# A graph attention layer on one core: a new order of the first slots and of the last two duos

## The chip, the cores and the metric

The kernel runs on one core of one Trainium2 chip. The metric is the device time of one execution in microseconds (us); lower is better.

## What is computed

The input `x` holds 128 graphs of 128 nodes with 384 features, `adj` a 128 x 128 mask for each graph. All is float32.

```
h = max(layernorm(x), 0)
q, k, v = h @ Wq + bq, h @ Wk + bk, h @ Wv + bv        # 6 heads of 64
probs = softmax(q k^T / 8 + (0 where adj, else -9e15))  # per graph and head
out = x + (probs v) @ Wf + bf
```

## The kernel before

Two graphs make a **duo** (64 duos), four graphs a group whose q and k are made together. Every matrix product is made of three float16 products: an operand is split into an upper part (`_hi`, rounded by ScalarE) and a lower part (`_lo`, the rest, by VectorE or GpSimd), and `split_product` adds hi x hi, hi x lo and lo x hi in PSUM. The weights are scaled by powers of two first, which come from the largest entry of each: VectorE's `largest_of`, a transpose on TensorE (`turn_largest`), `common_power`, a product that spreads the result over the partitions (`spread_power`), and `scales_qk` and `scales_vf`.

One duo passes through this chain: load x (SP), `spread` and `mean_and_variance` (VectorE), `factors` (GpSimd), `norm` and `upper_h` (ScalarE), `lower_h` (GpSimd), a transposing DMA `turn_h` into `ht` (SP); then on TensorE `qk_tile` (nine matmuls of 512 columns; three per slot) and `values` (nine of 384 for each graph), whose results `qk_upper`, `v_upper` (ScalarE) and `qk_lower`, `lower_v` (VectorE) split; scores (`score_products`, 18 pairs of small matmuls per graph), `masked_scores` and `maxima` (VectorE), `exponentials` (ScalarE), `reciprocals` (VectorE), `normalised` (GpSimd), `upper_probs` (ScalarE), `lower_probs` (VectorE), a transposing DMA `turn` into `pt`, `context_products` (TensorE), `upper_context`, `lower_context`, `projection` (TensorE), `residual` (VectorE, which adds x plus the output bias prepared by GpSimd's `biased_x` in `x_res`) and `store`.

All this is written as **slots**: `slot(t, k)` with k = t modulo 4 holds, for each engine, a fixed list of steps for different duos (loads of duo t + 7, statistics of t + 6, norm t + 5, turn t + 4, q and k of t + 2, values of t, softmax of t - 1 and t - 2, projection of t - 4). Slots -7 to 7 are written out, 8 to 55 are a hardware loop, 56 to 61 are written out, and `ending()` holds the rest from duo 62 on. Each engine runs its list in order and waits for semaphores that count up (`wait(pe, masked, 2 * t + 1)`: the first graph of duo t has been masked). The SP queue issues all large DMAs in its own order. PSUM has 8 banks: `ps_s` (4), `ps_qk` (2) and `ps_m` (2). In even slots the scores of four graphs are made, two into `ps_s`, one into `ps_qk` and one into `ps_m`, so that the next use of the last two waits for the mask (`scores_of_group`):

```
score_products(ps_qk, k // 2, slice(2 * NODES, 3 * NODES))
...
score_products(ps_m, k // 2, slice(3 * NODES, 4 * NODES))
```

`output_bias` on TensorE multiplies bv by the float32 `w_raw_f` once; it stands in slot -1.

## Time and profile before

| | us |
|---|---|
| median of 3 runs (941.02 to 945.87) | 942.59 |
| the profiled execution | 939.24 |
| its span, first to last instruction | 937.4 |
| TensorE busy | 898.2 |
| VectorE busy | 766.8 |
| ScalarE busy | 755.4 |
| GpSimd busy | 552.4 |

PE is TensorE's matmuls, PEld its weight loads, DVE VectorE, ACT ScalarE, POOL GpSimd, SPq the issuing of SP's DMAs. Times of rows are in us from the start of the span. An engine's idle time matters only where another engine, in the end TensorE, waits for it.

### The profile page before, as it was taken

The page shows a single profiled execution, that of the slowest core. Times are in us where ns is not written, and L with a number is a line of the kernel's source. Part 1 is how long each engine was busy: PE and PEld are TensorE (multiplying, and loading weights), DVE is VectorE, ACT ScalarE, POOL GpSimd, SP SyncE. Part 2 cuts the span into 40 slices and gives each one's busy share as a digit, 9 for nine tenths or more (in the row PEclk, how much of TensorE's full clock was granted, in tenths as well). Part 3 has the DMA queues.
Part 4 walks back from the last instruction along what each step waited for, and adds up shares of the span by engine and source line. Part 5 has one row for each costly group of instructions (what it writes and reads, how often), then busy time and mean ns, then how long its engine had stood idle before and what let it go on. Part 6 is the DMA issues. An engine that isn't in the chain of part 4 may idle for free.

```text
span 937.4 us, 25570 instructions
## 1 busy us (share of the span) xinstructions
PE 898.2 (96%) x8653; PEld 524.2 (56%) x8653; DVE 766.8 (82%) x1308; ACT 755.4 (81%) x2246; POOL 552.4 (59%) x557
## 2 busy tenths in 40 slices
PE   3988999999999999999999999999999999999985
PEld 1444656555556555565655555655556565556653
DVE  5877888888888888888888888888888888878783
ACT  4678888888888888888888888888888888887782
POOL 4556656665565665565666556566556566643461
PEclk9999999999999999999999999999999999999999
DMA  8447787887677797677788767788766778867367
GB/s 243 108 102 152 144 173 182 186 197 159 158 159 174 173 204 174 147 170 168 176 185 195 161 157 162 168 179 204 170 160 155 173 175 188 191 137 140 96 154 162
DMA packets 375047, 156.18 MB, mean 167 GB/s; under 512 B 324185, under 2 KB 375010, under 8 KB 375010
## 3 DMA queue, kind: packets, MB, share of 16 engines
q1 hardware_dynamic: 374992, 155.70, 73.3%
q8 instruction: 21, 0.34, 0.1%
q14 instruction: 16, 0.13, 0.0%
q10 hardware_dynamic: 18, 0.00, 0.0%
HBM read 54.99 MB, written 25.17 MB: 86 GB/s over the span
## 4 chain that ended last, share of the span: by engine, by line
PE 88%; DMA 4%; DVE 3%; SPq 2%; ACT 1%; issue 1%; POOL 0%; ACTq 0%; DVEq 0%
PE ps_qk L338 38%; PE ps_m L338 37%; PE ps_s L394 7%; PE ps_s L383 3%; DMA pt<-parts 2%; PE ps_qk L383 2%; PE ps_m L383 2%; DMA ht<-h_parts 1%; DMA w_raw_k<-in_L_gnn_Wk 1%; DMA x_res<-in_x 0%; SPq L236 0%; ACT s L708 0%; SPq L212 0%; SPq L221 0%; DVE parts L912 0%
## 5 line engine op out<-in xcount | busy, mean ns | idle before, releaser
L1149 POOL TENSOR_TENSOR s<-s,inv_sums 128x768 f32<-128x768 f32 x122 | 179.3, 1469 | 232.7 <-DVE inv_sums L857 231.2
L604 ACT ACTIVATE s<-s,neg_max 128x128 f32<-128x128 f32 x732 | 282.4, 389 | 4.9 <-DVE neg_max L876 4.9
L338 PE MATMUL ps_m<-w_hi_v,ht 128*128 128x384 f16 x768 | 197.7, 326 | 0.0
L338 PE MATMUL ps_qk<-ht,w_hi_q 128*128 128x512 f16 x576 | 173.0, 382 | 8.8 <-DVE w_lo_q L758 3.4
L338 PE MATMUL ps_qk<-ht,w_hi_k 128*128 128x512 f16 x576 | 171.9, 380 | 0.0
L1141 POOL TENSOR_TENSOR x_res<-x_res,out_bias 128x768 f32<-128x768 f32 x60 | 110.3, 1838 | 59.2 <-DMA x_res<-in_x 59.1
L604 ACT ACTIVATION_READ_ACCUMULATOR s<-s,neg_max 128x1 f32 x732 | 138.2, 189 | 0.0
L338 PE MATMUL ps_m<-w_lo_v,ht 128*128 128x384 f16 x384 | 125.2, 326 | 0.0
L338 PE MATMUL ps_m<-w_hi_f,ct_hi 128*128 128x384 f16 x366 | 119.9, 328 | 3.4 <-DVE ct_lo L1006 2.0
L338 PE MATMUL ps_m<-w_lo_f,ct_hi 128*128 128x384 f16 x366 | 119.9, 328 | 0.0
L338 PE MATMUL ps_m<-w_hi_f,ct_lo 128*128 128x384 f16 x366 | 119.8, 327 | 0.0
L876 DVE TENSOR_REDUCE neg_max<-s 128x6 f32<-128x768 f32 x123 | 115.2, 937 | 0.0
L912 DVE TENSOR_TENSOR parts<-s,parts 128x768 f16<-128x768 f32 x121 | 113.4, 957 | 0.0
L1131 POOL TENSOR_TENSOR h_parts<-h,h_parts 128x768 f16<-128x768 f32 x64 | 105.4, 1646 | 10.3 <-ACT h_parts L645 9.0
L338 PE MATMUL ps_qk<-ht,w_lo_q 128*128 128x512 f16 x288 | 109.9, 382 | 0.0
L338 PE MATMUL ps_qk<-ht,w_lo_k 128*128 128x512 f16 x288 | 109.4, 380 | 0.0
L338 PEld LDWEIGHTS ps_m<-w_hi_v,ht 128*128 128x128 f16 x768 | 75.1, 98 | 53.1
L838 DVE SCALAR_TENSOR_TENSOR y<-ps_m,unscale,x_res 128x384 f32<-128x384 f32 x116 | 69.1, 613 | 40.8 <-PE ps_m L338 37.5
L624 ACT ACTIVATE parts<-s 128x768 f16<-128x768 f32 x121 | 97.7, 831 | 0.0
L634 ACT ACTIVATE h<-x_in,shift,rstd 128x384 f32<-128x384 f32 x128 | 88.7, 696 | 7.1 <-POOL shift L1116 7.1
L338 PEld LDWEIGHTS ps_qk<-ht,w_hi_q 128*128 128x128 f16 x576 | 53.7, 98 | 70.4 <-issue 11.4
L857 DVE RECIPROCAL inv_sums<-sums 128x6 f32<-128x6 f32 x122 | 22.7, 186 | 85.3 <-ACT s L604 85.3
(134 smaller groups left out, 1861.0 us busy)
## 6 DMA issues: line engine op xcount, KB each, us to landing
x_in<-in_x SPq DMA_DIRECT2D x128, 192.0 KB, 2.9
x_res<-in_x SPq DMA_DIRECT2D x128, 192.0 KB, 2.7
out<-y SPq DMA_DIRECT2D x120, 192.0 KB, 2.2
adj_in<-in_adj SPq DMA_DIRECT2D x32, 64.0 KB, 2.2
pt<-parts SPq DMA_TRANSPOSE x128, 3.8
out<-x_res SPq DMA_DIRECT2D x8, 192.0 KB, 2.7
ht<-h_parts SPq DMA_TRANSPOSE x64, 4.0
w_raw_q<-in_L_gnn_Wq SPq DMA_DIRECT2D x1, 576.0 KB, 5.4
```

Of the source, the lines that this page charges most:

```text
L338: last = mm(psum, parts_a[a](i), parts_b[b](i), start=n == 0, stop=n == len(todo) - 1)
L383: last = mm(banks[:, odd, pair * NODES:(pair + 1) * NODES], a[rows, group, pair, cols], b[rows, group, pair, cols], start=n == 0, stop=n == 2)
L394: last = mm(to[rows, at], a[:, ku, i, f:f + HEAD], pt[:, buffer(ku), i, b + odd * PAIRS + pair, :], start=n == 0, stop=n == 2)
L604: last = activation(s[:, buffer(ku), i, hd, :], s[:, buffer(ku), i, hd, :], ACT.Exp, bias=neg_max[:, ku, i, hd:hd + 1], accum_out=sums[:, ...
L624: activation(parts[:, b, i, 0, :], s[:, buffer(ku), i, :, :].rearrange("p h n -> p (h n)"), ACT.Copy).then_inc(parts_hi, 1)
L634: last = activation(h[:, b, :, i, :], x_in[:, r, i, :].rearrange("p (a n) -> p a n", a=KT), ACT.Relu, bias=shift[:, b, i, 1:2], scale=rstd ...
L838: nc.vector.scalar_tensor_tensor(out=y[:, i, :], in0=ps_m[:, i, 0:FEAT], scalar=unscale[:, 1:2], in1=x_res[:, k, i, :], op0=ALU.mult, op1= ...
L876: nc.vector.tensor_reduce(neg_max[:, ku, i, :], s[:, buffer(ku), i, :, :], AX.X, ALU.max, negate=True).then_inc(max_ready, 1)
L912: tt(parts[:, ku % 2, i, 1, :], s[:, buffer(ku), i, :, :].rearrange("p h n -> p (h n)"), parts[:, ku % 2, i, 0, :], ALU.subtract).then_inc ...
L1131: nc.gpsimd.tensor_tensor(h_parts[:, b, 1, :], h[:, b, :, :, :].rearrange("p a g n -> p (a g n)"), h_parts[:, b, 0, :], ALU.subtract).then ...
L1141: nc.gpsimd.tensor_tensor(x_res[:, r, :, :], x_res[:, r, :, :], out_bias[:, :].unsqueeze(1).to_broadcast([128, 2, FEAT]), ALU.add).then_in ...
L1149: nc.gpsimd.tensor_tensor(s[:, buffer(ku), i, :, :], s[:, buffer(ku), i, :, :], inv_sums[:, ku, i, :].unsqueeze(2).to_broadcast([128, HEAD ...
```

## The change

The slots from 3 to 61 keep their steps, but for ScalarE in slot 3, which leaves out two steps already made. Ahead of them and behind them the lists of all engines are written in another order:

- w_raw_f is loaded before w_raw_v, and duo 3's x later; the output bias is made on TensorE in slot -3, ahead of the first q tile, which waits for the lower part of Wq only before its last three products.
- The lower part of Wf is made by GpSimd in two instructions (`low_weight_f`) at the end of slot 1, no longer by VectorE.
- Slot 0 scores duo 0 right after its first tile, and duo 1 at its end, both into `ps_s` (`first_scores`); their softmax follows in slots 0 to 2, each one slot earlier than before. SP transposes duo 0's probabilities in slot 1.
- In the ending the scores of duos 62 and 63 come before projection 58, values of 63 go into `ps_s` later on, contexts and projections change banks; SP puts transposes ahead of stores; GpSimd adds the bias for duos 61 to 63 later; VectorE and ScalarE follow.

The core of the diff:

```diff
                 if static and t < RING:
-                    if t != 1 - TURN:
+                    if t not in (-TURN, 1 - TURN):
                         for i in range(2):
                             load_x(i, h_ready, t + LOAD - RING + 1)
+                    if t == 2 - LOAD:
+                        load_weight("f", Wf)
                     for i in range(2):
                         load_residual(i, v_ps, 2 * t + 2)
                     turn_h()
                     for i in range(2):
-                        store(i, y_ready, 2 * (t - LATE) + 1 + i)
-                        turn(i)
+                        if t == 1:
+                            turn(i, 1)
+                        elif t != 2:
+                            turn(i)
...
                 if static and t == 1 - TURN:
+                    for i in range(2):
+                        load_x(i, h_ready, t + LOAD - RING, 1)
                     load_weight("v", Wv)
-                    load_weight("f", Wf)
                     for i in range(2):
                         load_x(i, h_ready, t + LOAD - RING + 1)
...
                 turn(0, 61)
+                turn(1, 61)
+                turn(0, 62)
                 store(0, 59)
-                turn(1, 61)
+                turn(1, 62)
                 store(1, 59)
                 load_residual(63)
-                turn(0, 62)
                 store(0, 60)
+                turn(0, 63)
                 store(1, 60)
-                turn(1, 62)
-                turn(0, 63)
-                store(0, 61)
                 turn(1, 63)
-                store(1, 61)
-                for u in range(62, DUOS):
+                for u in range(61, DUOS):
                     for i in range(2):
                         store(i, u)
...
-                    if static and t == -AHEAD and i < 2:
-                        wait(pe, w_lo_ready, 1 + i)
+                    first = static and t == -AHEAD and i == 0
+                    if first:
+                        wait(pe, w_hi_ready, 1)
+                    if static and t == -AHEAD and i == 1:
+                        wait(pe, w_lo_ready, 2)
                     wait(pe, qk_out, 3 * (t + AHEAD) + i - 1)
-                    if k % 2 == 1 and i == 0:
+                    if k % 2 == 1 and i == 0 and (not static or t > 1):
                         wait(pe, masked, 2 * t + 1)
...
+                def first_scores(d):
+                    for i in range(2):
+                        wait(pe, masked, 2 * (d - 1) + 1 + i)
+                        score_products(ps_s[:, i, :, :], 0, slice((2 * d + i) * NODES, (2 * d + i + 1) * NODES))
+
                 if static and t == -1:
                     turn_largest(1)
+                    qk_tile(0)
+                    spread_power(1)
                     qk_tile(1)
-                    spread_power(1)
                     qk_tile(2)
-                    output_bias()
                     return
+                if static and t == 0:
+                    qk_tile(0)
+                    wait(pe, qk_out, 6)
+                    wait(pe, ob_ready, 1)
+                    wait(pe, unscale_ready, 3)
+                    first_scores(0)
+                    values(0)
+                    values(1)
+                    qk_tile(1)
+                    qk_tile(2)
+                    first_scores(1)
+                    return
+                qk_tile(0)
                 values(0)
                 values(1)
...
-                value(0, 62)
-                value(1, 62)
-                wait(pe, qk_out, 191)
-                projection(0, 58, ps_qk[:, 0, :])
+                for i in range(2):
+                    wait(pe, y_ready, 2 * 57 + 1 + i)
+                    value_product(ps_m[:, i, 0:FEAT], i, 62 % RING, (v_ps, 1))
                 wait(pe, qk_out, 192)
-                projection(1, 58, ps_qk[:, 1, :])
                 scores(0, 62, ps_s[:, 0, :, :])
                 scores(1, 62, ps_s[:, 1, :, :])
-                value(0, 63)
-                value(1, 63)
-                wait(pe, y_ready, 2 * 58 + 2)
                 scores(0, 63, ps_qk)
                 wait(pe, masked, 2 * 62 + 1)
                 scores(1, 63, ps_s[:, 0, :, :])
                 wait(pe, masked, 2 * 62 + 2)
                 for i in range(2):
                     context(i, 59, ps_s[:, 1, i, :])
+                for i in range(2):
+                    wait(pe, v_ready, 2 * 62 + 1 + i)
+                    projection(i, 58, ps_m[:, i, :])
                 wait(pe, masked, 2 * 63 + 1)
                 for i in range(2):
                     context(i, 60, ps_qk[:, i, :])
-                for i in range(2):
-                    wait(pe, v_ready, 2 * 63 + 1 + i)
+                wait(pe, masked, 2 * 63 + 2)
+                for i in range(2):
+                    value_product(ps_s[:, 0, i, 0:FEAT], i, 63 % RING, (v_ps, 1))
+                for i in range(2):
+                    wait(pe, y_ready, 2 * 58 + 1 + i)
                     projection(i, 59, ps_m[:, i, :])
-                wait(pe, masked, 2 * 63 + 2)
-                for i in range(2):
-                    projection(i, 60, ps_s[:, 0, i, :])
-                for i in range(2):
-                    context(i, 61, ps_s[:, 1, i, :])
+                wait(pe, ct_lo_ready, 61)
+                for i in range(2):
+                    context(i, 61, ps_qk[:, i, :])
+                for i in range(2):
+                    projection(i, 60, ps_s[:, 1, i, :])
+                wait(pe, ct_lo_ready, 62)
+                for i in range(2):
+                    context(i, 62, ps_qk[:, i, :])
                 for i in range(2):
                     wait(pe, y_ready, 2 * 59 + 1 + i)
                     projection(i, 61, ps_m[:, i, :])
                 for i in range(2):
-                    context(i, 62, ps_qk[:, i, :])
-                for i in range(2):
+                    context(i, 63, ps_s[:, 0, i, :])
                     wait(pe, y_ready, 2 * 60 + 1 + i)
-                    projection(i, 62, ps_s[:, 0, i, :])
-                    context(i, 63, ps_s[:, 1, i, :])
-                for i in range(2):
-                    wait(pe, y_ready, 2 * 61 + 1 + i)
+                    projection(i, 62, ps_s[:, 1, i, :])
+                for i in range(2):
                     wait(pe, ct_lo_ready, 64 + i)
-                    projection_product(ps_m[:, i, 0:FEAT], i, 1, (proj_ps, 1))
+                    projection_product(ps_qk[:, i, 0:FEAT], i, 1, (proj_ps, 1))
 
...
+                if static and t == 0:
+                    qk_upper(0)
+                    exponentials(0, 0, 0, 0)
+                    exponentials(0, 0, 0, 1)
+                    v_upper(0)
+                    qk_upper(1)
+                    v_upper(1)
+                    exponentials(1, 0, 0, 0)
+                    qk_upper(2)
+                    exponentials(1, 0, 0, 1)
+                    norm(0)
+                    norm(1)
+                    upper_h()
...
+                if static and t == 0:
+                    qk_lower(0)
+                    masked_scores(0, 0, 0)
+                    maxima(0, 0, 0)
+                    masked_scores(1, 0, 0)
+                    maxima(1, 0, 0)
+                    reciprocals(0, 0, 0)
+                    lower_v(0)
+                    qk_lower(1)
+                    lower_v(1)
+                    spread()
+                    qk_lower(2)
+                    spread_done()
+                    mean_and_variance()
+                    reciprocals(1, 0, 0)
...
+            def low_weight_f():
+                pool.wait_ge(ob_ps, 1)
+                pool.wait_ge(w_hi_ready, 4)
+                nc.gpsimd.tensor_tensor(w_raw["f"][:, :, :], w_raw["f"][:, :, :],
+                                        w_scale[:, 3:4].unsqueeze(2).to_broadcast([128, KT, FEAT]), ALU.mult).then_inc(f_scaled, 1)
+                pool.wait_ge(f_scaled, 1)
+                nc.gpsimd.tensor_tensor(w_lo["f"][:, :, :], w_raw["f"][:, :, :], w_hi["f"][:, :, :], ALU.subtract
+                                        ).then_inc(w_lo_f_ready, 1)
 
...
+                if static and t in (-1, 0, 1):
+                    if t == -1:
+                        mask_of_group(0, 0)
+                    else:
+                        lower_h(t + TURN, (k + TURN) % 2)
+                    if t == 0:
+                        normalised(0, 0, 0)
+                        normalised(1, 0, 0)
+                    factors()
+                    if t == 1:
+                        low_weight_f()
                     return
...
                 mask_of_group(62)
+                normalised(0, 61)
                 biased_x(60)
-                normalised(0, 61)
-                biased_x(61)
                 normalised(1, 61)
                 lower_probs(0, 61)
                 normalised(0, 62)
                 lower_probs(1, 61)
-                biased_x(62)
                 normalised(1, 62)
-                biased_x(63)
+                biased_x(61)
                 normalised(0, 63)
                 normalised(1, 63)
-
-            slots(pool, slot, ending, weights)
+                biased_x(62)
+                biased_x(63)
+
+            slots(pool, slot, ending)
 
 
```

VectorE's and ScalarE's lists in the ending change with TensorE's. What the rows of the order show, at three places (names are as in the trace; a row is one instruction, x2 a repeated one).

TensorE's first instructions, before (`ps_s<-ident` and `<-diagonal` are the transposes and products for the weights' scales):

```order
L350 MATMUL ps_s<-ident,bias_rows 128x9
L354 MATMUL ps_s<-ident,largest 2x128
L358 MATMUL ps_s<-diagonal,ones 128x2
L338 MATMUL ps_qk<-ht,w_hi_q 128x512 x2
L338 MATMUL ps_qk<-ht,w_lo_q 128x512
L338 MATMUL ps_qk<-ht,w_hi_q 128x512 x2
```

and now:

```order
L359 MATMUL ps_s<-ident,bias_rows 128x9
L363 MATMUL ps_s<-ident,largest 2x128
L367 MATMUL ps_s<-diagonal,ones 128x2
L354 MATMUL ps_s<-w_raw_f,bv_wide 128x384 x3
L347 MATMUL ps_qk<-ht,w_hi_q 128x512 x6
L347 MATMUL ps_qk<-ht,w_lo_q 128x512 x3
```

The output bias (three products with w_raw_f) has moved here from slot -1, and the six products with w_hi_q stand together.

VectorE in slot 0 and at the start of slot 1, before (`s<-` is the masking, `neg_max` the maxima, `inv_sums` the reciprocals):

```order
L849 SCALAR_TENSOR_TENSOR k_lo<-ps_qk,qk_bias,k_hi 128x512
L867 SCALAR_TENSOR_TENSOR s<-ps_s,unscale,mask 128x768 x2
L867 SCALAR_TENSOR_TENSOR s<-ps_qk,unscale,mask 128x768
L867 SCALAR_TENSOR_TENSOR s<-ps_m,unscale,mask 128x768
L876 TENSOR_REDUCE neg_max<-s 128x6 x2
L857 RECIPROCAL inv_sums<-sums 128x6
L849 SCALAR_TENSOR_TENSOR q_lo<-ps_qk,qk_bias,q_hi 128x512
```

and now, from slot 0's first lower part on:

```order
L914 SCALAR_TENSOR_TENSOR q_lo<-ps_qk,qk_bias,q_hi 128x512 x2
L932 SCALAR_TENSOR_TENSOR s<-ps_s,unscale,mask 128x768
L941 TENSOR_REDUCE neg_max<-s 128x6
L932 SCALAR_TENSOR_TENSOR s<-ps_s,unscale,mask 128x768
L941 TENSOR_REDUCE neg_max<-s 128x6
L922 RECIPROCAL inv_sums<-sums 128x6
L988 TENSOR_TENSOR v_lo<-ps_m,v_hi 128x384
```

Masks read `ps_s` alone, and each maximum follows its mask.

GpSimd's ending, before (`s<-s,inv_sums` is a normalising, `x_res` the bias addition, `parts` a lower part):

```order
L1192 TENSOR_TENSOR x_res<-x_res,out_bias 128x768
L1181 TENSOR_TENSOR s<-s,inv_sums 128x768
L1192 TENSOR_TENSOR x_res<-x_res,out_bias 128x768
L1181 TENSOR_TENSOR s<-s,inv_sums 128x768
L1187 TENSOR_TENSOR parts<-s,parts 128x768
L1181 TENSOR_TENSOR s<-s,inv_sums 128x768
L1187 TENSOR_TENSOR parts<-s,parts 128x768
L1192 TENSOR_TENSOR x_res<-x_res,out_bias 128x768
L1181 TENSOR_TENSOR s<-s,inv_sums 128x768
L1192 TENSOR_TENSOR x_res<-x_res,out_bias 128x768
L1181 TENSOR_TENSOR s<-s,inv_sums 128x768 x2
```

and now:

```order
L1320 TENSOR_TENSOR s<-s,inv_sums 128x768
L1331 TENSOR_TENSOR x_res<-x_res,out_bias 128x768
L1320 TENSOR_TENSOR s<-s,inv_sums 128x768
L1326 TENSOR_TENSOR parts<-s,parts 128x768
L1320 TENSOR_TENSOR s<-s,inv_sums 128x768
L1326 TENSOR_TENSOR parts<-s,parts 128x768
L1320 TENSOR_TENSOR s<-s,inv_sums 128x768
L1331 TENSOR_TENSOR x_res<-x_res,out_bias 128x768
L1320 TENSOR_TENSOR s<-s,inv_sums 128x768 x2
L1331 TENSOR_TENSOR x_res<-x_res,out_bias 128x768 x2
```

The last two normalisings (duo 63) have both remaining bias additions behind them.

## Rows read from the trace of the kernel before

**Rows 1.** The page, busy time of each engine.
```profile
PE 898.2 (96%) x8653; PEld 524.2 (56%) x8653; DVE 766.8 (82%) x1308; ACT 755.4 (81%) x2246; POOL 552.4 (59%) x557
```
**Rows 2.** Stretches: length, busy of PE, PEld, DVE, ACT, POOL; clock; DMA; GB/s.
```profile
17.36:100.00 82.64, 74.41 (x630) 39.74 (x630) 64.01 (x114) 61.38 (x161) 49.42 (x59) 1.00 0.64 146
100.00:884.00 784.00, 782.88 (x7602) 459.67 (x7597) 658.63 (x1118) 656.80 (x1977) 473.38 (x464) 1.00 0.75 169
889.30:934.40 45.10, 34.38 (x397) 21.12 (x395) 29.49 (x44) 25.59 (x90) 19.33 (x13) 0.96 0.73 163
917.50:920.30 2.80, 2.79 (x9) 1.29 (x10) 0.00 (x0) 0.00 (x0) 2.61 (x2) 0.51 1.57 287
```
**Rows 3.** TensorE's waits, 17 to 100 us: total, times, longest.
```profile
PE ps_qk L338 <- DMA ht<-h_parts: 3.3, 2, 1.7
PE ps_qk L383 <- DVE k_lo L849: 1.8, 2, 1.4
PE ps_qk L338 <- DVE s L867: 1.7, 1, 1.7
```
**Rows 4.** TensorE's waits, 889 to 938 us.
```profile
PE ps_s L394 <- DMA pt<-parts: 3.5, 2, 2.0
PE ps_m L338 <- DVE ct_lo L1006: 2.0, 1, 2.0
PE ps_s L338 <- DVE ct_lo L1006: 2.0, 1, 2.0
```
**Rows 5.** Timeline of the start: start, duration, engine, instruction; landing of those transposes.
```profile
11.01 3.77 SPq L221 DMA_TRANSPOSE ht<-h_parts  x2
11.68 1.64 POOL L1131 TENSOR_TENSOR h_parts<-h,h_parts 128x768 f16<-128x768 f32 x1 [0.70 <-ACT h_parts L645]
...
13.38 0.58 PE L358 MATMUL ps_s<-diagonal,ones 2*128 2x2 f32 x2 [1.58 <-DVE diagonal L785]
...
17.36 1.01 PE L338 MATMUL ps_qk<-ht,w_hi_q 128*128 128x512 f16 x2 [3.39 <-DVE w_lo_q L758]
...
22.43 0.66 PE L338 MATMUL ps_qk<-ht,w_hi_k 128*128 128x512 f16 x2
...
32.49 2.10 PE L345 MATMUL ps_s<-w_raw_f,bv_wide 128*128 128x384 f32 x6
...
DMA to landing us min/median/max: 3.8/3.8/3.8
```
**Rows 6.** Groups by line: busy, mean ns of one, idle before it.
```profile
L867 DVE SCALAR_TENSOR_TENSOR s<-ps_s,unscale,mask 128x768 f32<-128x768 f32 x62 | 60.2, 1013 | 2.4
L1149 POOL TENSOR_TENSOR s<-s,inv_sums 128x768 f32<-128x768 f32 x122 | 179.3, 1469 | 232.7 <-DVE inv_sums L857 231.2
```
**Rows 7.** TensorE's timeline, three of the waits in the fill.
```profile
48.11 0.59 PE L338 MATMUL ps_qk<-ht,w_hi_q 128*128 128x512 f16 x2 [1.69 <-DVE s L867]
...
70.12 0.23 PE L383 MATMUL ps_qk<-k_hi,q_hi 64*128 64x128 f16 x2 [1.39 <-DVE k_lo L849]
...
84.10 0.59 PE L338 MATMUL ps_qk<-ht,w_hi_q 128*128 128x512 f16 x2 [1.59 <-DMA ht<-h_parts]
```
**Rows 8.** GpSimd's timeline, while VectorE makes w_lo_k.
```profile
17.22 1.37 POOL L1108 TENSOR_TENSOR shift<-moments,minus_one 128x2 f32<-128x2 f32 x1
```
**Rows 9.** GpSimd's timeline, end.
```profile
917.69 1.80 POOL L1192 TENSOR_TENSOR x_res<-x_res,out_bias 128x768 f32<-128x768 f32 x1 [6.00 <-DMA x_res<-in_x]
919.45 2.90 POOL L1181 TENSOR_TENSOR s<-s,inv_sums 128x768 f32<-128x768 f32 x2
```
**Rows 10.** Timeline of VectorE and SP, end.
```profile
911.07 1.43 DVE L1020 TENSOR_TENSOR parts<-s,parts 128x768 f16<-128x768 f32 x1
...
913.57 0.91 DVE L1020 TENSOR_TENSOR parts<-s,parts 128x768 f16<-128x768 f32 x1
...
926.12 1.42 SPq L296 DMA_TRANSPOSE pt<-parts  x1
...
934.45 0.62 DVE L1028 SCALAR_TENSOR_TENSOR x_res<-ps_m,unscale,x_res 128x384 f32<-128x384 f32 x1 [0.85 <-PE ps_m L338]
```

More of the change, by code:

```diff
@@ L365, in weights @@
                     spread_power(0)
+                    output_bias()
             pe.wait_ge(pool_const, 6)
@@ L423, in values @@
                         wait(pe, w_lo_ready, 3)
-                    if k % 2 == 1:
+                    if k % 2 == 1 and (not static or t > 1):
                         wait(pe, masked, 2 * t + 2)
@@ L865, in masked_scores @@
                     wait(dve, parts_lo, (2 * u - 3 if b == 0 else 2 * u - 7) + i)
-                    banks = ps_s[:, i, :, :] if b == 0 else (ps_qk, ps_m)[i]
+                    banks = ps_s[:, i, :, :] if b == 0 or static and u == 1 else (ps_qk, ps_m)[i]
                     nc.vector.scalar_tensor_tensor(
@@ L1041, in ending @@
                 maxima(0, 62)
-                masked_scores(1, 62, ps_s[:, 1, :, :])
+                for i in range(2):
+                    lower_v(i, 62, ps_m[:, i, :])
+                masked_scores(0, 63, ps_qk)
                 reciprocals(1, 61)
+                masked_scores(1, 63, ps_s[:, 0, :, :])
                 maxima(1, 62)
-                masked_scores(0, 63, ps_qk)
                 reciprocals(0, 62)
+                for i in range(2):
+                    residual(i, 58, ps_m[:, i, :])
@@ L1047, in ending @@
                 maxima(0, 63)
+                reciprocals(1, 62)
+                maxima(1, 63)
                 lower_context(59, ps_s[:, 1, :, :])
-                lower_v(0, 63)
-                lower_v(1, 63)
+                lower_probs(0, 62)
+                residual(0, 59, ps_m[:, 0, :])
+                reciprocals(0, 63)
                 lower_context(60, ps_qk)
-                masked_scores(1, 63, ps_s[:, 0, :, :])
-                maxima(1, 63)
-                reciprocals(1, 62)
@@ L1065, in ending @@
+                lower_context(61, ps_qk)
+                lower_probs(1, 63)
+                residual(1, 60, ps_s[:, 1, 1, :])
+                for i in range(2):
+                    lower_v(i, 63, ps_s[:, 0, i, :])
+                lower_context(62, ps_qk)
                 for i in range(2):
                     residual(i, 61, ps_m[:, i, :])
-                lower_context(62, ps_qk)
-                lower_probs(1, 63)
                 for i in range(2):
-                    residual(i, 62, ps_s[:, 0, i, :])
@@ L1071, in ending @@
-                last_lower_context(0)
-                last_lower_context(1)
+                    last_lower_context(i)
+                    residual(i, 62, ps_s[:, 1, i, :])
                 for i in range(2):
-                    residual(i, 63, ps_m[:, i, :])
+                    residual(i, 63, ps_qk[:, i, :])
             slots(dve, slot, ending, weights)
```

217 lines of the change are left out of this document (137 added, 80 removed).

## The prediction

> **What bounds the kernel now.** I read the page first: TensorE is busy 898.2 of 937.4 us [rows 1], so a new order can return at most about 39 us plus what matmuls lose at the lower clock. The stretches say where: from 100 to 884 us TensorE lacks 1.1 of 784 us, and that middle runs the same slots before and after. The idle time is at the two ends [rows 2]. Before its first product at 17.36 it does next to nothing. From 17.36 to 100 it is idle for 8.23 us. From 889.3 to 934.4, its last instruction, 45.1 us, it works 34.38 us, of which 2.79 are at about half clock (0.51).
>
> The waits say for what. In the fill: 3.3 us on two transposes of h, 1.8 on lower parts of k, 1.7 on masked scores [rows 3]. In the ending: ct_lo twice 2.0, transposes of the probabilities 3.5 us, and smaller ones [rows 4]. These are links of one chain per duo: scores, mask, maximum, exponential, sum, normalising on GpSimd, upper and lower part, transpose, context, projection. The last duos have nothing behind them to cover that chain.
>
> **The start, until the first product.** q's first tile starts at 17.36, put down to w_lo_q. The edit that asks for w_lo_q only after six matmuls suggests a start at 15.7, when the upper part is there. I give it nothing: the same tile needs duo 1's transposed h. Its lower part ends at 11.68 + 1.64 = 13.32, the second of the two transposes is issued at once, and 3.8 us later, at 17.2, it has landed [rows 5]. That is 0.1 us behind what is removed.
>
> What does gain is the output bias. Its three products (six passes) stand at 32.49 for 2.10 us, between needed tiles, and go to the place right after the scale of q and k (13.98). They need bv spread (a short copy on GpSimd, ahead of the lower part of duo 0, which isn't the later of the two) and w_raw_f, whose load takes the place of duo 3's x load (384 KB): 192 KB more, 1.3 us at the 146 GB/s that the fill moved on average [rows 2], and it is issued long before. At half rate they take 2 x 2.10 = 4.2 us less the gaps, so they end near 18.0 and push the first tile 0.6 us back. The first tiles step by 0.43 us per 512 columns (1.2 GHz) from 17.36 to 22.43, twelve steps, afterwards by 0.216 (2.4 GHz) [rows 5]: 2.6 us lost. The engine was idle before it. With the bias ahead, part of the slow stretch falls on the bias; I count 1.8 of the 2.6 as saved. Sum: +0.6 - 2.1 - 1.8 = -3.3 us.
>
> **Slots -2 to 3.** I walked TensorE's tiles (1.95 us), values (1.46 each) and scores (0.55 each, 18 pairs) against VectorE (a mask 1.01, other wide steps 0.9) and GpSimd (a normalising 1.47) [rows 6]. New waits: w_raw_v now follows duo 3's x, and its maximum stands ahead of qk_lower(0), so diagonal 1 comes near 27.6 while the tile ahead of spread_power(1) ends near 26.5: 1.15 us. Slot 0's first tile waits for slot -1's second lower part, behind w_lo_v and out_bias: 0.85. Removed: the 0.3 and 0.2 on q_lo and issue [rows 3], then 0.4 of the 1.8 on k_lo, and 1.69 on the mask, since duo 0 and duo 1 are now scored one after the other in ps_s, so that neither ps_qk nor ps_m waits for a mask [rows 7]. The wait on duo 5's transpose (the 1.7 of [rows 3]) stays: the transpose can't be issued before POOL's lower part, which I place behind normalised(0,0), normalised(1,0) and the factors, at 50.0; plus 4.3 is 54.3, against values and tiles that end at 52.6: 1.8 us. 1.39 at 70.12 shrinks to about 0.4, since slot 2's lower parts no longer stand behind probabilities; 0.7 on the mask and 0.3 on pt, before the first contexts, become 0.75; 1.59 at 84.10 stays, because the transpose of duo 7 is issued only after v_ps of slot 3 in both kernels. Waits after: 6.6 against 8.2, -1.6. **Fill: -3.3 - 1.6 = -4.9 us.**
>
> The lower part of w_f moves from VectorE to two GpSimd instructions. No row has 1152 elements there; by 1.47 and 1.64 for 768 [rows 5, 6] they take 1.5 times that, 2.2 + 2.5 = 4.7 us. Bounds: 3.1 us, as if the width cost nothing, and 6.3, twice that. At 4.7 the mask of duos 2 and 3 is ready 0.5 us before VectorE asks; at 6.3 it is 1.1 late. I take 4.7 and keep the 1.1 for the range.
>
> At this place a rule can be weighed. The row: GpSimd's L1108, on two elements, took 1.37 us while VectorE made w_lo_k [rows 8]. The Trainium skill, "SBUF — State Buffer", section "Who interferes with whom", says that a VectorE instruction with two SBUF inputs and a GpSimd instruction that reads SBUF exclude each other, and the later one waits for the whole of the other. By that rule the trace's 1.37 is a wait, and the longer of the two new GpSimd instructions could hold up a VectorE subtraction by up to 2.5 us: the fill would give -2.4 and the sum 932.3, inside the forecast's own range; without the rule it is -4.9.
>
> **The ending.** GpSimd's order is where most is lost: x_res of duo 63 is loaded late, the bias addition to it starts at 917.69 after 6.00 idle us, and both normalisings of duo 63 stand behind it, until 922.35 [rows 9]. The first had its reciprocals just before VectorE's next instruction, at 913.57 [rows 10]. Everything of duo 63 follows: parts, transposes (the last issued 926.12), context, projection, and the last residual at 934.45; the end comes 2.95 later, at 937.4 [rows 10]. The change puts both bias additions of duos 62 and 63 behind the normalisings. It also puts scores of 62 and 63 ahead of projection(58), values of 63 after them into ps_s, and the transposes ahead of stores.
>
> I walked it from 889.3, where both orders agree. Work: 34.38 - 1.4 (nine steps of 0.32 rather than 0.16) = 33.0, so no order ends TensorE before 922.3. With the new order: scores(1,63) end 895.2 (not 900.5); contexts 59 to 897.1; projections 58 to 900.1; contexts 60 to 901.4; values 63 to 904.3; 1.0 idle until ct_lo of 59 (905.3), because upper_context(59) now stands behind upper_probs(1,61); 0.8 until ct_lo of 60; contexts 61 and projections 60 to 913.3; 1.8 until ct_lo of 61 (915.1). Duo 63's sums are ready 907.5 and 911.3, normalised 910.0 and 912.8, lower parts 913.7 and 916.4, transposes issued 914.5 and 917.0, landed 4.1 later at 921.1; last context 922.1, last projection 926.5. Idle and small gaps: 4.2 us against 10.7 plus 1.4 of half clock: **-7.9 us**. In it 1.4 us are for VectorE subtractions beside GpSimd, bounded by 0.91 undisturbed and 1.43 disturbed [rows 10]. SP's part: a transpose issue costs 1.4 us (4.1 to land), a store 0.4; turn(1,63) stands behind store(1,60), which waits for residual(1,60); with that residual 1 us later the end is 1 us later.
>
> **Sum.** -4.9 - 7.9 = -12.8 us. Profiled execution: 939.24, of which 937.4 are span; 926.4 after. Against the median of 942.59, which lies 3.35 higher, 929.8; I say 930.
>
> **Rivals.**
> (a) Forecast, both ends gain, 924 to 934: 0.62.
> (b) The fill gives it back: PE stands in front of the same h transposes and late lower parts (3.3 us of rows 3 stay in any order, v's load is later), only 7.9 of the ending remain: 934.7. For it: most fill waits end on VectorE or a DMA. Against: the bias' 2.1 us are really gone from between tiles. 0.16.
> (c) The ending gains half: VectorE and SP are as full as before and TensorE waits for ct_lo three times instead; -4 there, -4.9 in the fill: 933.7; with (b) too, 938.5. For it: two 2.0 us waits on ct_lo now, and ScalarE's contexts further back. Against: the 6.00 us GpSimd wait sits on the chain alone. 0.12.
> (d) The change does not do what it says: the last residual is fixed by stores and x_res loads (DMA share 1.57 in one stretch [rows 2]), and all stays within 0.5%, 938 to 947: 0.06.
> (e) Slower: the shorter fill brings the loop into another phase, and scores_of_group waits for the last lower part of k in every pair of slots as it does once at 70.12 (1.39 us [rows 7]). Some 27 pairs x 1.39 = 37.5 us, so 967; it decides from 12.8 / 27 = 0.47 us per pair on. Against: VectorE and ScalarE are each about 84% busy in 100 to 884 and catch up. 0.04.
>
> **Numbers.** A difference of 0.5%, 4.7 us, is about what a measurement of this kernel can tell from no change. Faster by more: (a), (b) and nearly all of (c), 0.90; within: (d) and a rest, 0.06; slower: 0.04. Range 924 to 937: it leaves out (d), (e) and a little on either side. Its low end is a fill in which the waits of 1.15 and 0.85 don't come and an ending near its work bound (another -4); its high end is (b) with a lost 2 us in the ending.
>
> **What would show it.** First product still at 17.2 to 18.2, after L354 at about 14; the 1.69 before slot 1 gone; duo 5's transpose still waited for; TensorE's idle time up to 100 us near 7 after its first tile; the middle within 2 us of idle; in GpSimd's ending no wait for x_res ahead of a normalising; TensorE done 8 us earlier, counted from values(0,62). Wrong would be: idle time between 100 and 884, GpSimd's two w_f instructions above 6.3 us together, or ct_lo waits above 5 us in the ending.

## The result and the profile after

The kernel after the change takes 930.74 us (median of 4 runs, 930.36 to 931.96) against 942.06 for the kernel before (4 runs, 941.02 to 945.87): ratio 0.988, 95% interval 0.9857 to 0.9903, so it is faster by some 11 us. Its profiled execution took 930.36 us with a span of 928.6.

The page's first row answers to [rows 1], and the stretches of the same stages to [rows 2] (length, busy of PE, PEld, DVE, ACT, POOL, granted clock, DMA share, GB/s):

```profile
PE 897.5 (97%) x8653; PEld 524.3 (56%) x8653; DVE 766.6 (83%) x1307; ACT 754.9 (81%) x2246; POOL 556.3 (60%) x559
```
```profile
17.01:100.00 82.99, 74.23 (x638) 39.58 (x637) 65.60 (x116) 63.47 (x168) 51.34 (x57) 0.98 0.62 142
886.90:926.20 39.30, 32.77 (x397) 20.64 (x395) 30.05 (x45) 25.28 (x90) 21.57 (x13) 1.00 0.89 192
```

The first product of the values of duo 62 is the mark between the halves, since both orders agree up to there. It starts at 886.91 instead of 889.31, so in this pair of traces the fill gained 2.4 us; from it to the end of the span it is 41.69 instead of 48.09, so the ending gained 6.4. Together 8.8, as the two profiled executions differ (939.24 - 930.36 = 8.88). The medians differ by 11.3, so one pair doesn't tell it all. The profiled executions of the experiments below, e1 to e9, give the same numbers again (all us). The fifth column is the mark less the idle time between 100 and 880, since that comes from waits on transposes in the unchanged middle and differs from one execution to the next:

| kernel | first product | idle 100 to 880 | mark | mark less idle | mark to end of span |
|---|---|---|---|---|---|
| before | 17.36 | 1.1 | 889.31 | 888.2 | 48.1 |
| e1, e4, e6 (old fill) | 17.92, 17.91, 18.04 | 4.5, 3.2, 2.8 | 893.30, 891.79, 891.27 | 888.8, 888.6, 888.5 | 41.5, 48.0, 47.9 |
| after | 17.01 | 1.1 | 886.91 | 885.8 | 41.7 |
| e2, e5 (new fill) | 17.61, 17.39 | 2.4, 2.1 | 886.73, 886.14 | 884.4, 884.0 | 50.0, 52.3 |
| e7 (bias back) | 16.59 | 2.6 | 887.02 | 884.4 | 41.6 |
| e3, e8 (v behind q_lo) | 17.24, 17.91 | 2.1, 4.0 | 885.78, 888.24 | 883.6, 884.2 | 41.5, 40.2 |
| e9 (both) | 16.94 | 2.0 | 886.91 | 884.9 | 40.7 |

In the fifth column the old fill gives 888.2 to 888.8, mean 888.5; the new one 885.8, 884.4 and 884.0, mean 884.7. So the fill is worth 3.8 us, and the trace of after is its poorest case. This takes the idle time of the middle to be independent of the fill, which isn't shown: the marks as they stand differ by 4.8 us on average (891.4 and 886.6). The table also says why the pair of traces shows less than the medians. The profiled execution of before waited only 1.1 us in the middle, the three others with the old fill 2.8 to 4.5, while their endings are equally long where the ending is old (48.1, 48.0, 47.9). So it was quick largely by its middle, not by its ending.

In the fill, TensorE's idle time after the first product has not shrunk: 82.99 - 74.23 = 8.76 us against 8.23. The waits from 17 to 100 us answer to [rows 3] (total, times, longest):

```profile
PE ps_qk L347 <- DMA ht<-h_parts: 3.2, 2, 1.7
PE ps_qk L347 <- DVE q_lo L914: 2.0, 1, 2.0
PE ps_qk L347 <- DVE k_lo L914: 1.8, 1, 1.8
PE ps_qk L393 <- DVE k_lo L914: 0.8, 1, 0.8
PE ps_s L404 <- DVE s L932: 0.8, 1, 0.8
```

The 1.7 us on masked scores is gone, and 2.0 us on q_lo is new. The timeline of the start, which answers to [rows 5], shows where it comes from (start, duration, engine, instruction, idle before it):

```profile
13.44 3.73 PE L354 MATMUL ps_s<-w_raw_f,bv_wide 128*128 128x384 f32 x6
...
17.01 1.46 PE L347 MATMUL ps_qk<-ht,w_hi_q 128*128 128x512 f16 x6
...
20.98 1.35 DVE L830 TENSOR_REDUCE largest<-w_raw_v 128x1 f32<-128x1152 f32 x1 [1.38 <-DMA w_raw_v<-in_L_gnn_Wv]
...
22.25 0.74 DVE L914 SCALAR_TENSOR_TENSOR q_lo<-ps_qk,qk_bias,q_hi 128x512 f16<-128x512 f32 x1
...
23.05 0.73 PE L347 MATMUL ps_qk<-ht,w_hi_k 128*128 128x512 f16 x2 [1.99 <-DVE q_lo L914]
...
24.00 1.06 PE L347 MATMUL ps_qk<-ht,w_hi_k 128*128 128x512 f16 x2
...
26.77 0.62 PE L347 MATMUL ps_qk<-ht,w_hi_q 128*128 128x512 f16 x2
```

The bias product L354 fills the engine until the first tile, whose matmuls now step by 0.216 us at once (1.46 us for six; before, 1.01 for two). But VectorE stands in front of the search for the largest entry of w_raw_v, whose load lands at 20.95; the first lower part of q stands behind that search; TensorE waits for it 1.99 us and then works on at steps of 0.43 us until 26.78, where the granted clock of 23 to 27 us is 0.57. Nine matmuls take 3.73 us instead of 1.95, so 1.8 us are lost beside the 2.0. In the traces of e2 and e5, which have the same fill, the wait is 1.04 and 1.66 us and the steps behind it stay at 0.22. Their next tile starts at 25.64 and 25.20 instead of 26.77, which is most of the 1.4 and 1.8 us by which their marks less idle are earlier.

In the ending, GpSimd no longer waits for x_res ahead of a normalising; its timeline answers to [rows 9]:

```profile
906.78 3.63 POOL L1320 TENSOR_TENSOR s<-s,inv_sums 128x768 f32<-128x768 f32 x2
910.38 2.52 POOL L1331 TENSOR_TENSOR x_res<-x_res,out_bias 128x768 f32<-128x768 f32 x1
913.82 1.81 POOL L1331 TENSOR_TENSOR x_res<-x_res,out_bias 128x768 f32<-128x768 f32 x1 [0.92 <-DMA x_res<-in_x]
```

TensorE's waits after 886 us answer to [rows 4]:

```profile
PE ps_qk L404 <- DVE ct_lo L1126: 2.4, 2, 1.8
PE ps_s L404 <- DMA pt<-parts: 1.2, 1, 1.2
PE ps_m L347 <- DVE ct_lo L1126: 1.1, 1, 1.1
PE ps_s L393 <- DVE s L1110: 0.7, 1, 0.7
```

And the chain that ended last runs through SP's queue, the row of which answers to [rows 10] (start, duration of the issue; then of the chain: start, us, what):

```profile
910.05 0.92 SPq L295 DMA_DIRECT2D x_res<-in_x  x2
911.79 0.34 SPq L308 DMA_DIRECT2D out<-x_res  x1
912.23 2.04 SPq L303 DMA_TRANSPOSE pt<-parts  x1
```
```profile
912.23 5.87 DMA pt<-parts
...
918.15 0.69 PE ps_s L404 x18
...
922.60 2.94 PE ps_qk L347 x18
```

From 918.15 on TensorE never waits again: the landing of the transpose of graph (0,63) sets the end, and it took 5.87 us. Two 192 KB loads of x_res were issued just ahead of it; whether they are the reason comes with e8.

### The profile page after: what moved, and what is told of

Its sections match the earlier page's. It is cut to its first block, busy times and chain, and to the rows that moved or that the text cites. A ratio compares the mean times of both kernels' runs of the same rounds, so it can differ in the third digit from the quotient of the medians.

```text
span 928.6 us, 25575 instructions
## 1 busy us (share of the span) xinstructions
PE 897.5 (97%) x8653; PEld 524.3 (56%) x8653; DVE 766.6 (83%) x1307; ACT 754.9 (81%) x2246; POOL 556.3 (60%) x559
## 4 chain that ended last, share of the span: by engine, by line
PE 89%; DMA 3%; ACT 2%; DVE 2%; POOL 1%; SPq 1%; issue 1%; ACTq 0%; DVEq 0%
PE ps_qk L347 38%; PE ps_m L347 37%; PE ps_s L404 7%; PE ps_s L393 4%; PE ps_m L393 2%; PE ps_qk L393 2%; DMA pt<-parts 1%; DMA ht<-h_parts 1%; ACT s L773 1%; POOL s L1320 1%; DMA w_raw_v<-in_L_gnn_Wv 1%; DMA x_in<-in_x 0%; SPq L207 0%; SPq L223 0%; POOL parts L1326 0%
## 5 line engine op out<-in xcount | busy, mean ns | idle before, releaser
L347 PE MATMUL ps_m<-w_hi_v,ht 128*128 128x384 f16 x756 | 194.6, 326 | 0.0
L347 PE MATMUL ps_m<-w_lo_v,ht 128*128 128x384 f16 x378 | 123.2, 326 | 0.0
L347 PEld LDWEIGHTS ps_qk<-ht,w_hi_k 128*128 128x128 f16 x576 | 56.4, 98 | 63.9 <-DVE q_lo L914 2.5
```

The lines of the kernel that those rows point to most:

```text
L347: last = mm(psum, parts_a[a](i), parts_b[b](i), start=n == 0, stop=n == len(todo) - 1)
```

## The experiments

**The two halves apart.** e1 is the kernel before with the new ending alone, e2 the kernel after with the old ending.

```
e1: before, with ending() of SP, TensorE, ScalarE, VectorE and GpSimd from after
e2: after,  with ending() of all five from before
```

> The kernel before with the new ending alone (all engines), the old fill. My theory: the two ends are independent because TensorE never waits between 100 and 880 us. From values(0,62) to the end the two traces differ by 48.1 - 41.7 = 6.4 us, so the span falls by 6.4 us to about 931 and the ratio is 0.993. Rival: the ending gains only because the shorter fill brings VectorE and ScalarE to the ending further ahead; then less than 4 us.

> The changed kernel with the old ending, the new fill alone. My theory: values(0,62) starts 2.4 us earlier than before, as it did with both parts, so the span falls by 2.4 us to about 935, ratio 0.9975, and GpSimd waits 6 us for x_res ahead of duo 63's normalising again. Rival: the old ending gives the fill's gain back, ratio 1.000; or the fill is worth the 4.9 us predicted, ratio 0.995.

The ending alone took 935.73 us (6 runs, 934.01 to 937.17), ratio 0.9924 (0.9904 to 0.9944), as expected. The fill alone took 939.79 us (12 runs, 935.43 to 942.73), ratio 0.997 (0.9953 to 0.9987). The product, 0.989, is the whole change within its interval. Behind the new ending, 0.9924 against 0.988 leaves 0.0044 for the fill, some 4 us. In the trace of the first, the same waits as after stand in the ending (ct_lo 2.4 and 1.1, a transpose 1.1). The old ending in the second takes 50.0 us, not 48.1, with waits of the same length; its stretch (columns as above) shows why:

```profile
886.73:934.40 47.67, 37.17 (x397) 22.16 (x395) 30.09 (x45) 25.59 (x90) 19.33 (x13) 0.89 0.69 158
```

The same 397 matmuls are busy for 37.17 us, against 34.38 in [rows 2] and 32.77 after: granted clock 0.89, 0.96, 1.00. So how much is lost to half clock behind the old ending's 2 us waits changes from trace to trace. The mean clock of the timed runs agrees: 0.995 to 0.998 for the kernel before (one execution of 3345.69 us left out), 0.993 to 0.998 for e2, 0.998 to 1.000 for all kernels with the whole new ending. It explains only a part of the spread of some 8 us: of the 56 executions of before that were timed beside the experiments, the 27 at 0.998 take 941.3 on average and the 9 at 0.995 take 943.0, but those at 0.998 alone reach from 938.1 to 944.1. The rest stays open.

**The search for the value weight behind q_lo (e3).** In the kernel after, VectorE makes the first lower part before it waits for w_raw_v.

```
             if static and t == -2:
-                largest_of("v")
                 qk_lower(0)
+                largest_of("v")
                 largest_of("f")
```

> The changed kernel, but in slot -2 VectorE makes the first lower part of q before the maximum of w_raw_v, which waits for its load. My theory of the missing fill gain: that maximum (20.98 to 22.25) held q_lo back, TensorE waited 1.99 us and came back at half clock for a tile. Here the wait of 1.99 is gone, the tile at 20.9 runs at 0.22 us steps, and the following waits for the scale and the lower parts take back about 1.2 of the 3.7 us: 2.5 us faster than the changed kernel, span about 926, ratio 0.9855 to before. Rival: the load of w_raw_v itself bounds the chain to w_lo_v and the bias, and nothing is gained (span 928.6).

929.90 us (5 runs, 929.08 to 930.62), ratio 0.9867 (0.9846 to 0.9888), 0.8 us less than after, where 2.5 were expected; the two intervals overlap. Two of its waits from 12 to 100 us:

```profile
PE ps_s L367 <- DVE diagonal L853: 1.9, 2, 1.0
PE ps_s L404 <- DVE s L932: 1.4, 1, 1.4
```

The wait on q_lo is gone, but a second 1.0 us on the diagonal of the v and f scale has come, and 1.4 instead of 0.8 on masked scores ahead of the first contexts. The engine arrives earlier at the next late step. Mark less idle is 883.6, 0.4 us below e5's and 2.2 below that of after, the poorest trace of its fill.

**GpSimd's order, alone and left out.** The prediction put most of the ending's loss on GpSimd's wait for x_res. e4 is the kernel before with only the new list of GpSimd; e5 is the kernel after with GpSimd's list as it was.

```
 e4, in before (e5 is the same edit backwards, in after)
                 mask_of_group(62)
-                biased_x(60)
                 normalised(0, 61)
-                biased_x(61)
+                biased_x(60)
                 normalised(1, 61)
...
-                biased_x(62)
                 normalised(1, 62)
-                biased_x(63)
+                biased_x(61)
                 normalised(0, 63)
                 normalised(1, 63)
+                biased_x(62)
+                biased_x(63)
```

> The kernel before with one list changed: GpSimd's ending adds the bias for duos 61, 62 and 63 later, the last two behind duo 63's normalisings. My theory: the 6.0 us wait for x_res of duo 63 was the largest single loss; the sums of graph 0 were there 5.8 us before its normalising, of graph 1 about 3.5 us before its own, so the last transpose and the end come about 3 us earlier, ratio 0.997. Rival: the ct_lo chain of TensorE bounds the ending anyway, 0 to 1 us.

> The changed kernel with GpSimd's old list in the ending (bias for duo 63 ahead of duo 63's normalisings). GpSimd's new list alone gained nothing in the old ending. Theory A: there the last transpose was held by a second link, the parts of duo 63 behind context 62 on ScalarE and VectorE, and the new ending has that link removed; so here the GpSimd wait lies bare: normalised(0,63) starts near 915.6 instead of 906.8, the transposes of duo 63 come about 6 us later, span about 934.5, ratio near 0.9945. Theory B: the place of the bias additions never mattered and the other lists make the whole gain: span 928.6, ratio 0.988.

Alone it is worth nothing: 941.72 us (12 runs), ratio 0.9997 (0.9981 to 1.0013). The other way round it costs everything: the new kernel without it takes 942.50 us (12 runs), ratio 1.0019 (1.0005 to 1.0033), 11.8 us more than with it and far more than the 6 us expected. The timeline of GpSimd and VectorE, and TensorE's longest wait, of e5:

```profile
915.53 1.80 POOL L1331 TENSOR_TENSOR x_res<-x_res,out_bias 128x768 f32<-128x768 f32 x1 [8.11 <-DMA x_res<-in_x]
917.29 2.89 POOL L1320 TENSOR_TENSOR s<-s,inv_sums 128x768 f32<-128x768 f32 x2
```
```profile
919.66 1.33 DVE L1140 TENSOR_TENSOR parts<-s,parts 128x768 f16<-128x768 f32 x1 [8.83 <-ACT parts L780]
...
921.45 0.94 DVE L1126 TENSOR_TENSOR ct_lo<-ps_qk,ct_hi 128x768 f16<-128x768 f32 x1
```
```profile
PE ps_qk L404 <- DVE ct_lo L1126: 12.8, 2, 11.2
```

In the new order the parts of duo 63 stand ahead of context 61 on ScalarE and VectorE. So when GpSimd is late with duo 63, everything of duo 61 is late too, and TensorE stands 11.2 us in one piece. The rest of the ending needs GpSimd's new list to be harmless at all, and GpSimd's new list needs the rest to be worth something.

**Why GpSimd's order alone gave nothing (e6).** In e4's trace the probabilities of duo 63 are normalised by 921.98, 30.2 us after the mark (before: 33.0), yet the last transpose is issued at 928.50: its parts stand behind context 62 on ScalarE and VectorE. e6 is e4 with them ahead.

```
e4 ->  ScalarE                          VectorE
                 upper_probs(0, 63)                     residual(i, 61, ps_m[:, i, :])
-                upper_context(62, ps_qk)       -       lower_context(62, ps_qk)
                 upper_probs(1, 63)                     lower_probs(1, 63)
+                upper_context(62, ps_qk)       +       lower_context(62, ps_qk)
```

> The kernel before with GpSimd's new ending list and one swap more: ScalarE and VectorE make the upper and lower part of duo 63's second graph before those of context 62. Theory A: this is the second link; the last transpose is issued about 3 us earlier than 928.5 (at about 925), TensorE's 1.5 us wait for it goes, and the end comes 1.5 to 2.5 us earlier: ratio 0.998. Theory B: TensorE's own order (projections waiting for ct_lo) bounds the ending: no gain, ratio 1.000.

941.17 us (12 runs), ratio 0.9995 (0.9979 to 1.0011). The last transpose is now issued at 926.43, 35.2 us after the mark instead of 36.7, TensorE's last wait for one is gone, and mark to end stays at 47.9. A row of TensorE's timeline, the stretch around it, and pieces of the chain that ended last:

```profile
919.35 0.48 PE L338 MATMUL ps_m<-w_hi_f,ct_hi 128*128 128x384 f16 x1 [1.99 <-DVE ct_lo L1006]
```
```profile
917.00:922.00 5.00, 3.01 (x23) 1.50 (x18) 1.89 (x3) 2.15 (x3) 3.79 (x3) 0.55 1.23 254
```
```profile
919.35 5.53 PE ps_m L338 x18
924.88 1.15 PE ps_qk L394 x36
...
926.89 0.97 DVE ct_lo L1006
...
928.00 1.62 PE ps_s L338 x9
```

The old TensorE list has the projections of 61 directly behind the wait for their ct_lo; they then run at half clock, 18 matmuls in 5.5 us (919.35 to 924.88, steps of 0.32 us instead of 0.16 for most of them). Context 62 follows, its lower part, and another wait of 1.99 us ahead of projection 62 at 928.00. No transpose stands in the chain behind this any more, and the end comes no sooner. So beside duo 63's chain TensorE has one of its own that ends at about the same time, and shortening the first alone gives nothing.

**The output bias back in slot -1 (e7).** The kernel after, with the bias product and its rounding at their old places on TensorE and VectorE.

```
                 if t == -3:
                     spread_power(0)
-                    output_bias()
...
                     qk_tile(2)
+                    output_bias()
                     return
```

> The changed kernel with the output bias product back in slot -1 behind the last q and k tile, and out_bias behind both lower parts. The prediction gave its move 3.9 us (2.1 out of the middle, 1.8 of half clock). By that the span rises by 2 to 4 us to about 931.5, ratio 0.991. Rival: the move only shifted the half-clock stretch to the tile at 23.05, and in slot -1 the product lies in the 1.78 us that TensorE waits for k_lo anyway; then within 0.7 us of the changed kernel, ratio 0.988.

930.42 us (5 runs, 927.69 to 932.00), ratio 0.9882 (0.9863 to 0.9902): the same as after, 930.74. TensorE's timeline says why:

```profile
16.59 2.72 PE L347 MATMUL ps_qk<-ht,w_hi_q 128*128 128x512 f16 x6 [2.04 <-DMA ht<-h_parts]
...
20.38 1.05 PE L347 MATMUL ps_qk<-ht,w_hi_k 128*128 128x512 f16 x2
...
31.74 2.10 PE L354 MATMUL ps_s<-w_raw_f,bv_wide 128*128 128x384 f32 x6
33.67 0.59 PE L347 MATMUL ps_qk<-ht,w_hi_q 128*128 128x512 f16 x2
```

In after, the tile of that last row is this one:

```profile
35.20 0.59 PE L347 MATMUL ps_qk<-ht,w_hi_q 128*128 128x512 f16 x2 [1.78 <-DVE k_lo L914]
```

The first tiles go at half rate again, and so arrive at q_lo when it is ready: no wait, and no return to the slow step. And the product lies where TensorE otherwise waits for k_lo, 1.78 us in after and 1.70 in e5: with 2.10 us of product there, slot 0's first tile follows without a wait, and the first scores start at 35.89, as they do in e5 (35.90). So what the early product saved was given back twice: its half-rate part by the wait on q_lo, and its 2.1 us by the wait on k_lo. And the first tile starts at 16.59, released by the transpose of h, while every kernel with the old fill, whose first product asks for w_lo_q, started it between 17.36 and 18.04.

**A better ending (e8).** In e3, context 61 is put ahead of the parts of (0,63) on ScalarE and VectorE, and on SP the first transpose of duo 63 ahead of the x load, the second right behind it, and both ahead of the stores that stood before them (the expectation puts both ahead of the load, which the edit doesn't). On VectorE residual(0, 60) stands between the steps shown.

```
  SP                         ScalarE / VectorE
      store(1, 59)                   exponentials / reciprocals(1, 63)
+     turn(0, 63)            +       upper / lower_context(61, ps_qk)
      load_residual(63)              upper / lower_probs(0, 63)
+     turn(1, 63)            -       upper / lower_context(61, ps_qk)
      store(0, 60)
-     turn(0, 63)
      store(1, 60)
-     turn(1, 63)
```

> The previous variant with w_raw_v's maximum behind q_lo, and in the ending context 61 split ahead of the parts of (0,63) on ScalarE and VectorE, and on SP both transposes of duo 63 ahead of stores and of duo 63's x load. Theory: TensorE waits 1.8 us for ct_lo of 61 and then 1.2 us for a transpose that took 5.9 us to land behind a 384 KB load; both shrink, and the end comes 1.5 to 2.5 us earlier than in that variant: span about 925.5, ratio 0.9845. Rival: the later x load of duo 63 delays its bias and the last residual, and nothing is gained (927.3).

928.34 us (4 runs, 927.79 to 930.16), ratio 0.986 (0.9843 to 0.9877), the fastest median here, though its interval overlaps that of e3. SP's timeline, TensorE's two waits on the transposes, and its waits after 880 us:

```profile
912.58 1.41 SPq L303 DMA_TRANSPOSE pt<-parts  x1
914.05 1.66 SPq L295 DMA_DIRECT2D x_res<-in_x  x2
915.80 1.96 SPq L303 DMA_TRANSPOSE pt<-parts  x1
```
```profile
917.07 0.25 PE L404 MATMUL ps_s<-pt,v_hi 128*64 128x128 f16 x2 [0.65 <-DMA pt<-parts]
920.15 0.25 PE L404 MATMUL ps_s<-pt,v_hi 128*64 128x128 f16 x2 [0.81 <-DMA pt<-parts]
```
```profile
PE ps_m L347 <- DVE ct_lo L1126: 1.1, 1, 1.1
PE ps_qk L404 <- DVE ct_lo L1126: 0.6, 1, 0.6
```

The context of (0,63) starts 4.5 us after the issue of its transpose, not 5.9, and the 1.8 us wait on ct_lo of 61 is gone. Mark to end is 40.2 us (40.7 in e9, which has the same ending), against 41.5 to 41.7 in the four traces with the change's own ending.

What made the landing long isn't shown by this. In e1, e3 and e7, with the change's order, it took 5.7 to 5.8 us, as in after. But in e8 the second transpose, issued right behind the two loads, landed in 4.3 us, no later than the first one ahead of them (4.4), and in the kernel before one right behind two such loads took 4.6.

**Both ideas of the fill at once (e9).** e8 with the bias product back in slot -1, as e7 has it.

> This is the run before it that was fastest (search for the value weight's largest entry behind duo 0's lower query part, context 61 and the transposes of duo 63 each one step earlier in the ending; 928.3 us) with the output-bias product and its rounding back in slot -1, as the kernel before had them. Theory A (what is left in the fill is set by the landings of duo 1's and duo 3's transposed h and by the lower parts, so the place of the bias product is worth nothing, as it was in the kernel after the change, where moving it back gave 930.4 against 930.7): 928 to 929 us, ratio 0.986, and the waits of TensorE between 10 and 100 us trade places but keep their sum within 1 us. Theory B (with the value weight's search out of the way the bias product is now what fills the half-rate stretch before the first tile, so putting it back lets that cost be seen): the first tile starts near 16.6 us at half rate and the values of slot 62 start 2 us later than before, 930.5 us, ratio 0.988. Theory C (the two edits of the fill add up, since the bias product in slot -1 stands where TensorE waits for duo 0's lower parts): 926.5 us, ratio 0.984.

930.81 us (6 runs, 928.56 to 933.19), ratio 0.9893 (0.9869 to 0.9917), which is theory B's number, though not its mark 2 us later; mark less idle is 884.9 against 883.6 (e3) and 884.2 (e8). But its interval overlaps that of e8. That the early bias product is worth about 1 us once nothing waits for w_raw_v is likely, not settled.

## Why the prediction was right, and where it was wrong

The total, 930 us, was met at 930.7, and both halves gained, the ending more than the fill, as forecast. That the number came so close is partly luck: of the terms several missed, and they missed both ways. The sum against the profiled execution was -12.8; the pair of traces shows -8.8, and by the table the two orders differ by 3.8 in the fill and 6.5 in the ending, -10.3. The prediction carried its sum from the profiled execution over to the median, 3.35 us higher. By the table, that execution was quick largely because it waited only 1.1 us in the middle; half clock in the old ending, 1.4 us in it and over 4 in e2, adds to the spread.

- **The start, w_lo_q asked for later: worth nothing.** Not so: with the bias out of the way (e7, e9) the first tile starts at 16.6 and 16.9 instead of 17.4 to 18.0. Duo 1's lower part ends at 12.7 and 13.1 there, not at 13.32, and so its transpose lands sooner; in e4, with the old fill, it ended at 12.60 and the tile still started at 17.91, behind w_lo_q. The prediction read the margin of 0.1 us from one trace. In the kernel after this is hidden, since TensorE then is still at the bias product.
- **The output bias, -3.3 us: this step failed, it is worth 0** in the change as it stands (e7). Each part of it happened: nothing between tiles, first tiles at the fast step. The text had placed the new wait behind w_raw_v at the diagonal (1.15 us near 27.6), with the first tiles slow and late at q_lo. They arrived fast, and the wait fell on q_lo two tiles sooner, 1.0 to 2.0 us, in the trace of after with 1.8 us of slow steps behind it. And the wait for slot -1's second lower part, counted apart at 0.85, came at 1.7 to 1.8 in the place from which the product's 2.1 us had been taken.
- **Slots -2 to 3, -1.6 us.** With the bias back the fill still gains 888.5 - 884.4 = 4.1 us, so the rest of the fill was worth more than the 1.6 named, by the start (some 1 us) and by sizes of waits. The 1.69 on masked scores went; duo 5's transpose was still waited for (1.47 for 1.8), k_lo at slot 2 came down to 0.83 (for 0.4), the first contexts' wait was 0.80 (for 0.75). Slot 0's first tile waited 1.78, not 0.85. Idle time up to 100 us is 8.8, not about 7. **The fill gave 3.8 us (4.8 by the marks as they stand) for 4.9**, by two errors of opposite sign.
- **low_weight_f, 4.7 us, mask ready 0.5 us early.** 2.11 + 2.37 = 4.5 us; the mask was ready at 67.5 and VectorE's next step that needs one began at 67.61: the duration right, the margin thinner.

```profile
58.88 2.11 POOL L1217 TENSOR_TENSOR w_raw_f<-w_raw_f,w_scale 128x1152 f32<-128x1152 f32 x1 [0.23 <-issue]
61.06 2.37 POOL L1220 TENSOR_TENSOR w_lo_f<-w_raw_f,w_hi_f 128x1152 f16<-128x1152 f32 x1
...
66.90 0.62 POOL L1249 TENSOR_SCALAR mask<-adj_in 128x512 f32<-128x512 uint8 x1
```

- **The rule that was weighed.** No VectorE step beside these two was stretched (0.75, 0.56 and 0.56 us as elsewhere); the lower parts that fell there read PSUM, so each has one SBUF input. Elsewhere a subtraction on VectorE of 0.95 us takes 1.91 beside GpSimd's lower part of h, and 1.36 in the ending. The Trainium skill, "SBUF — State Buffer", section "Who interferes with whom", has it that a VectorE instruction with two SBUF inputs and a reading GpSimd instruction exclude each other: by that rule, the trace agrees. The fill of -2.4 that it would have given is met by the pair of traces by coincidence, for another reason, the wait on q_lo.

```profile
50.45 1.64 POOL L1256 TENSOR_TENSOR h_parts<-h,h_parts 128x768 f16<-128x768 f32 x1
```
```profile
50.99 1.91 DVE L981 TENSOR_TENSOR parts<-s,parts 128x768 f16<-128x768 f32 x1
...
909.88 1.36 DVE L1140 TENSOR_TENSOR parts<-s,parts 128x768 f16<-128x768 f32 x1 [1.00 <-ACT parts L780]
```

- **The ending, -7.9 us: 6.4 to 6.6 measured.** Most of the walk held: three waits on ct_lo of 1.1, 0.6 and 1.8 us (predicted 1.0, 0.8, 1.8), no half clock, no wait for x_res ahead of a normalising, the transpose of (0,63) issued 25.3 us after the mark (25.2). The mis-sized term is its landing, 5.87 us and not 4.1; with the transpose first it is 4.4 in e8, and the cause of the difference stays open.
- **"GpSimd's order is where most is lost", "sits on the chain alone": wrong.** Alone its new list gives 0; left out it costs 11.8. Beside the 6.00 us ran TensorE's own chain of ct_lo, projection at half clock, context and ct_lo again, of about the same length.
- **Rivals.** (c)'s mechanism, waits on ct_lo in place of the old ones, didn't decide: they sum to 3.5 us, under the 5 that was named. (b)'s did for one term, the bias. (d) and (e) did not show: the middle lacks 1.1 to 4.5 us in all kernels, old and new.

## What to carry to other kernels

Look at which second chain of the same length runs beside a long wait before giving that wait a price: one of two taken out gives nothing, and an order that puts other work behind the wait makes it cost more. When an edit lets an engine arrive earlier and faster, work out first which operand it now meets, and what a wait there does to its clock. And split a difference at a mark at which both orders agree, over several executions: one pair of traces here gave the fill 2.4 us where seven gave 3.8.

## What the hardware showed that was not expected

- The same wait had two prices. In after's fill 1.99 us of waiting was followed by 3.7 us at steps of 0.43 us (granted clock 0.57 from 23 to 27 us), in e2 and e5 1.04 and 1.66 us by full steps, and so were after's waits of 1.78, 1.47 and 1.80 us at 35.20, 56.77 and 912.68. In the ending of before the wait of 1.99 us up to 917.51 was followed by half steps, the one up to 925.37 by full ones. What tells these apart isn't settled here.
- Before 22 us the matmuls step by 0.43 us although the column of the granted clock says 1.00 (before, 17.36 to 22.43). How many are slow depends on what ran before: twelve in the kernel before, with the engine idle ahead of them, none in after and e5 behind the bias product, some four in e2.
- A transposing DMA landed in 3.8 us in the fill [rows 5]. One in the ending took 5.7 to 5.9 us in four traces (after, e1, e3, e7) and 4.4 in e8, where SP's order differs.
